# A selective scan on one core: pairs of states per instruction, B rows kept in SBUF, du in PSUM

### What is the reference?

```python
proj = hidden_states @ W_in.T
u, gate = jnp.split(proj, 2, axis=-1)
...
u = jax.nn.silu(jnp.transpose(x, (0, 2, 1)) + conv_b)      # D = 1024 channels
ssm_p = u @ Wx.T
dt, Bm, Cm = jnp.split(ssm_p, [R, R + N], axis=-1)          # N = 16 states
...
delta = jax.nn.softplus(dt @ Wdt.T + dt_bias)

def step(state, xs):
    d_t, B_t, C_t, u_t = xs
    dA = jnp.exp(d_t[..., None] * A)
    state = dA * state + (d_t * u_t)[..., None] * B_t[:, None, :]
    y_t = jnp.einsum('bdn,bn->bd', state, C_t)
    return (state, y_t)
...
y = jnp.swapaxes(ys, 0, 1) + u * D_param
y = y * jax.nn.silu(gate)
return y @ W_out.T
```

### What does the change do?

One instruction now covers two states (1024 elements). The first decay of the second state is zero, cleared once, so that one scan starts afresh there. All 16 rows of B and of C for a sequence are copied to SBUF, through one bank each in turn, most of them while the first block of that sequence (or the one before it) runs. du is copied to PSUM by TensorE once a block, and the B product reads it there. GpSimd makes the B product of two of eight pairs. The gate of a block is made in that block, from weights loaded block by block. The output product is split into groups of blocks whose parts are added to X one by one; two groups of channels of the second sequence are left for the end.

```diff
-GATE_AT = [GATE_FROM + q * (GATE_TO - GATE_FROM) // (NK * 4) for q in range(NK * 4)]
-POOL_N = (5, 13)
-WO_AT = [BU + 18 + 27 * (q // DC) + 3 * (q % DC) for q in range(TS_ * DC)]
+PER = NS // 2
+NQ = NK * PER
+BQ_ = DC * PER
+POOL_P = (3, 7)
+BY_POOL = [q for q in range(NQ) if q % PER in POOL_P]
+RANK = [sum(p % PER not in POOL_P for p in range(q)) for q in range(NQ + 1)]
+AHEAD = {q - (2 if q % BQ_ == PER - 1 else 4): q for q in BY_POOL}
+LAG = 2
+FRONT = 9
...
+for i, row in enumerate(ROWS):
+    if row[1] == 0 and i >= FRONT:
+        ROW_AT.setdefault(int((i - FRONT) * 0.7), []).append(i)
+    elif row[1] == 1:
+        j, f = divmod(i - 2 * NS, 4)
+        ROW_AT.setdefault(2 * (BQ_ - PER) + 3 + int(3.1 * j + 0.8 * f), []).append(i)
+WO_GROUPS = [(0, (0, 1, 2, 3)), (0, (4, 5, 6, 7)), (1, (0, 1, 2, 3)), (1, (4, 5))]
+WO_REST = (6, 7)
...
-                V.tensor_tensor(DB[:, m % 3, :], DU[:, m // NS % 2, :], bank(RANK[m] % 2), ALU.mult)\
+                if p == 0:
+                    dve.wait_ge(dup_done, k + 1)
+                if r >= 2:
+                    dve.wait_ge(scan_done, RANK.index(r - 1))
+                V.tensor_tensor(DB[:, r % 2], bank(0).unsqueeze(1).broadcast_to([P, 2, S]), BR[:, 2 * p:2 * p + 2, :], ALU.mult)\
                  .then_inc(dbu_done, 1)
...
-                if m >= 4:
-                    dve.wait_ge(g_done, m - 3)
-                V.tensor_tensor_scan(HS[:, m % 4, :], bank(2 + m % 3), db, 0.0, ALU.mult, ALU.add)\
+                if q >= HN:
+                    dve.wait_ge(g_done, q - HN + 1)
+                V.tensor_tensor_scan(HF_[:, q % HN, :], bank(2 + 2 * (q % 2), 2), db.rearrange("p n t -> p (n t)"), 0.0,
+                                     ALU.mult, ALU.add).then_inc(scan_done, 1)
...
+            for q in range(NQ):
+                k, p = q // PER, q % PER
+                if q + 1 < NQ:
+                    times_b(q + 1)
+                scan(q)
+                for a in ADD_AT.get(q, ()):
+                    g, t = divmod(a, TS_)
+                    add_scan(a, TS_ * WO_GROUPS[g][0] + t, bank(MISC))
+                if k >= 1 and p == 1:
+                    gate(k - 1)
+                if k + 1 < NK and p == 3:
+                    delta(k + 1)
...
+                G_.tensor_tensor(DBP, DU[:, k % 2, :].unsqueeze(1).broadcast_to([P, 2, S]), BR[:, 2 * p:2 * p + 2, :], ALU.mult)\
+                  .then_inc(dbp_done, 1)
...
+                G_.tensor_tensor(G[q % GN], HF_[:, q % HN, :], CR[:, 2 * p:2 * p + 2, :].rearrange("p n t -> p (n t)"), ALU.mult)\
+                  .then_inc(g_done, 1)
...
+            for q in range(NQ):
+                k, p = q // PER, q % PER
+                times_c(q)
+                if p == 2 and k:
+                    times_gate(k - 1)
+                if p == 5 and k + 1 < NK:
+                    times_u(k + 1)
+                if q in AHEAD:
+                    pool_times_b(AHEAD[q])
...
+                if q >= 2 and h == 0:
+                    act.wait_ge(scan_done, q - 1)
+                A.activation(psum[:, at_ + h:at_ + S], D[k % 2][:, h:S], ACT.Exp,
+                             scale=AC[:, NS * (k % DC) + n:NS * (k % DC) + n + 1]).then_inc(da_done, 1)
...
+                T.matmul(bank((2, 3, 6)[i % 3] if i < FRONT else MISC), PICK[:, n, :], CS if kind == "C" else BS,
+                         start=True, stop=True).then_inc(row_ps, 1)
...
+            def copy_du(k):
+
+                pe.wait_ge(du_done, k + 1)
+                if k:
+                    pe.wait_ge(dbu_done, RANK[PER * k])
+                T.matmul(bank(0), ident, DU[:, k % 2, :], start=True, stop=True).then_inc(dup_done, 1)
...
+            for q in range(NQ + LAG):
+                k, p = q // PER, q % PER
+                for h in range(2):
+                    u = 2 * q + h
+                    if q >= LAG:
+                        sum_states(q - LAG, h)
+                    if q < NQ and p == 0 and h == 1 and k + 1 < NK:
+                        delta_in(k + 1)
+                    if q < NQ and p in (4, 5):
+                        to_gate(k, 2 * (p - 4) + h)
...
+                    for i in ROW_AT.get(u, ()):
+                        row(i)
+                    for g, t, c in WO_AT.get(u, ()):
+                        out_group(g, t, c)
+                    if p == PER - 2 and h == 1 and k + 1 < NK:
+                        copy_du(k + 1)
...
+            transpose_ln(3, range(2))
+            for i, c in itertools.product(range(TS_), WO_REST):
+                if i == 0 and c == WO_REST[0]:
+                    pe.wait_ge(y_done, NK - 1)
+                if i == 0 and c == WO_REST[-1]:
+                    pe.wait_ge(y_done, NK)
+                out_scan(1, i, c, bank(2 + i), c == WO_REST[0], c == WO_REST[-1])
```

More of the change, by code:

```diff
@@ L101, with rows @@
 SP_ = 80
-UNITS = DC * NB * NS
-BU = DC * NS
 NK = DC * NB
-GATE_FROM, GATE_TO = 20, 112
-GATE_AT = [GATE_FROM + q * (GATE_TO - GATE_FROM) // (NK * 4) for q in range(NK * 4)]
-CROW_AT = {(0, n): n for n in range(4, NS)}
-CROW_AT.update({(1, n): BU - NS + 3 + n for n in range(NS)})
-POOL_N = (5, 13)
-BROW_AT = {(1, 0): BU + 3, (1, 1): BU + 4}
-BY_POOL = [m for m in range(UNITS) if m % NS in POOL_N]
-RANK = [sum(q % NS not in POOL_N for q in range(m)) for m in range(UNITS + 1)]
-WO_AT = [BU + 18 + 27 * (q // DC) + 3 * (q % DC) for q in range(TS_ * DC)]
+PER = NS // 2
[7 more added lines that the diff above has]
+FRONT = 9
+ROWS = []
+def rows():
+    r = [[("B", b, n) for n in range(NS)] for b in range(NB)]
+    c = [[("C", b, n) for n in range(NS)] for b in range(NB)]
+    ROWS.extend(c[0][0:2] + r[0][0:4])
+    for n in range(4, NS, 2):
+        ROWS.extend(r[0][n:n + 2] + c[0][n - 2:n])
+    ROWS.extend(c[0][NS - 2:])
+    for n in range(0, NS, 2):
+        ROWS.extend(r[1][n:n + 2] + c[1][n:n + 2])
+rows()
+ROW = {row: i for i, row in enumerate(ROWS)}
+ROW_AT = {}
+for i, row in enumerate(ROWS):
[6 more added lines that the diff above has]
+WO_REST = (6, 7)
+WO_TILES = [(g, t) for g in range(len(WO_GROUPS)) for t in range(TS_)]
+WO_FROM, WO_STEP = (70, 148, 200, 238), (10, 10, 8, 4)
+WO_AT = {}
+for g, t in WO_TILES:
+    for i, c in enumerate(WO_GROUPS[g][1]):
+        WO_AT.setdefault(WO_FROM[g] + WO_STEP[g] * t + 2 * i, []).append((g, t, c))
+ADD_AT = {}
+for g, t in WO_TILES:
+    ADD_AT.setdefault((WO_FROM[g] + WO_STEP[g] * t + 2 * len(WO_GROUPS[g][1]) + 1) // 2, []).append(TS_ * g + t)
+NADD = len(WO_TILES) + TS_
 NE, RR = 16, 64
@@ new lines, in build @@
+        CV = at(o, 2 * S).rearrange("p (k t) -> p k t", k=2)
+        G = [at(o, 2 * S), at(o + 2 * S, 2 * S), at(39460, 2 * S)]; o += 4 * S
+        assert o <= 39460
+        GN = len(G)
+        D = [at(40484, S), at(52321, S)]
+        WG = at(41000, 2 * EC * P).rearrange("p (k c n) -> p k c n", k=2, c=EC)
+        WO = at(42024, 4 * E).rearrange("p (c n) -> p c n", c=4)
+        SS, SQ, RMS, RES2 = (at(42024 + S * k, S, SP_) for k in range(4))
+        WB = at16(42024 + S, 2 * S, SP_).rearrange("p (k t) -> p k t", k=2)
@@ L298, in build @@
+        GT = at(50600, S)
+        CP = at(51240, DC * 7).rearrange("p (c n) -> p c n", n=7)
+        LW = at(51296, 1, SP_)
+        WD = at(51297, DI, RK)
+        CS = at16(52833, S, SP_)
         PICK = at16(small + 144, NS * P, SP_).rearrange("p (n m) -> p n m", n=NS)
[L299 to L303, removed]
+        MISC, YS, DT = 1, 6, 7
@@ L438, in _ @@
             sp.wait_ge(w3_tr, NH)
[L439 to L443, removed]
+            sp.dma_start(AC, acol).then_inc(ld_ac, 16)
+            wo = w_out.rearrange("(c p) n -> p c n", p=P)
+            for k in range(NK):
+                if k >= 2:
+                    sp.wait_ge(g_ps, k - 1)
+                c = k % DC
+                sp.dma_start(WG[:, k % 2], wi[:, :, DI + c * P:DI + c * P + P]).then_inc(ld_wg[k % 2], 16)
+                if k == 4:
+                    sp.wait_ge(bs_done, NB)
+                    sp.dma_start(WO, wo[:, 0:4, :]).then_inc(ld_wo, 16)
+                if k == 10:
+                    sp.wait_ge(wo_ps, TS_)
+                    sp.dma_start(WO, wo[:, 4:8, :]).then_inc(ld_wo, 16)
+                if k == 13:
+                    sp.wait_ge(wo_ps, 2 * TS_)
+                    sp.dma_start(WO, wo[:, 0:4, :]).then_inc(ld_wo, 16)
+                    sp.dma_start(BF, lora_b.rearrange("(c p) n -> p c n", p=P)).then_inc(ld_moe, 16)
+            sp.wait_ge(wo_ps, 3 * TS_)
+            sp.dma_start(WO, wo[:, 4:8, :]).then_inc(ld_wo, 16)
+            sp.wait_ge(dbu_done, RANK[NQ])
+            sp.wait_ge(dbp_done, len(BY_POOL))
             sp.dma_start(BW, base_w.rearrange("(c p) n -> p c n", p=P)).then_inc(ld_moe, 16)
@@ L799, in delta @@
                 dve.wait_ge(sp_done, k + 1)
[L800 to L812 removed]
+                V.tensor_tensor(D[k % 2], D[k % 2], bank(DT), ALU.add).then_inc(d_done, 1)
@@ L827, in gate @@
             def gate(k):
                 b, c = divmod(k, DC)
[L830 to L838, removed]
```

(163 more changed lines are left out.)

295 lines of the change are left out of this document (114 added, 181 removed).

### What did one profiled run look like?

The page is one execution under the profiler, slowest core; times in us unless marked ns, Lnnn a source line. Parts: engine busy times, 40 slices in busy tenths (PEclk is TensorE's granted clock), DMA queues, the critical chain, the costliest instruction groups (busy, mean ns, idle before and its releaser), DMA issues. The chain is left out here.

```text
span 1412.8 us, 13389 instructions
## 1 busy us (share of the span) xinstructions
PE 1202.0 (85%) x3932; PEld 505.4 (36%) x3932; DVE 1165.7 (83%) x1554; ACT 814.6 (58%) x1011; POOL 592.2 (42%) x598
## 2 busy tenths in 40 slices
PE   6778888888668898988798888999888888988998
PEld 4423333332333333433343233343233223325643
DVE  7878888885999999997677999999999999963311
ACT  1148888888798888984114866777744444411100
POOL 0276667653000000000000777888888888850000
PEclk9959999999888999999999999999989999998899
DMA  6000000000000000110100000000100000020000
GB/s 260 1 1 2 2 2 1 1 2 1 15 31 15 30 12 0 53 23 1 60 0 0 0 0 1 0 1 1 60 1 0 1 1 0 1 101 0 8 23 30
DMA packets 17271, 26.22 MB, mean 19 GB/s; under 512 B 7504, under 2 KB 7760, under 8 KB 16944
## 3 DMA queue, kind: packets, MB, share of 16 engines
q1 hardware_dynamic: 17200, 25.37, 5.3%
HBM read 23.13 MB, written 2.10 MB: 18 GB/s over the span
## 5 line engine op out<-in xcount | busy, mean ns | idle before, releaser
L1060 POOL TENSOR_TENSOR arena<-arena 128x512 f32<-128x512 f32 x256 | 325.5, 1282 | 70.5 <-DVE arena L824 66.3
L1617 PE MATMUL psum<-arena 128*128 128x512 f32 x512 | 281.1, 633 | 42.0 <-POOL arena L1060 40.0
L824 DVE TENSOR_TENSOR_SCAN arena<-psum,arena 128x512 f32<-128x512 f32 x256 | 308.6, 1210 | 4.0 <-ACT psum L1299 2.9
L1299 ACT ACTIVATE psum<-arena 128x512 f32<-128x512 f32 x256 | 175.5, 690 | 187.8 <-DVE arena L824 160.7
L1138 ACT ACTIVATE arena<-arena 128x1024 f32<-128x1024 f32 (+2 forms) x210 | 223.9, 1106 | 50.4 <-DVE arena L649 37.7
L649 DVE SCALAR_TENSOR_TENSOR arena<-arena 128x1024 f32<-128x1024 f32 (+2 forms) x182 | 207.0, 1188 | 0.0
L580 DVE TENSOR_REDUCE arena<-psum 128x1 f32<-128x512 f32 x256 | 169.6, 685 | 41.2 <-PE psum L1385 38.8
L1499 PE MATMUL psum<-arena 128*128 128x512 f32 (+1 forms) x352 | 166.5, 634 | 15.9 <-ACT arena L1173 15.9
L949 POOL TENSOR_TENSOR arena<-arena 128x4 f32<-128x4 f32 x8 | 8.9, 1115 | 395.0 <-DVE arena L473 395.0
L812 DVE TENSOR_TENSOR arena<-arena,psum 128x512 f32<-128x512 f32 x224 | 148.4, 663 | 11.7 <-PE psum L1610 10.4
L1089 ACT ACTIVATE arena<-psum 128x1024 f32<-128x1024 f32 x128 | 126.1, 1022 | 38.6 <-PE psum L1403 38.5
(11 more groups left out here) (164 smaller groups left out, 1627.2 us busy)
## 6 DMA issues: line engine op xcount, KB each, us to landing
arena<-w SPq DMA_DIRECT2D x20, 256.0 KB, 3.0
arena<-w_in SPq DMA_DIRECT2D x2, 2048.0 KB, 8.2
arena<-w SPq DMA_DIRECT2D x1, 2752.0 KB, 18.5
arena<-x SPq DMA_DIRECT2D x2, 1024.0 KB, 9.0
arena<-arena SPq DMA_DIRECT2D x128, 1.0 KB, 1.7
arena<-w_out SPq DMA_DIRECT2D x1, 2048.0 KB, 8.8
arena<-lora_b SPq DMA_DIRECT2D x1, 2048.0 KB, 8.5
out<-arena SPq DMA_DIRECT2D x8, 256.0 KB, 2.0
```

The costliest lines, as they stand in the source:

```text
L824: V.tensor_tensor_scan(HS[:, m % 4, :], bank(2 + m % 3), db, 0.0, ALU.mult, ALU.add)\
L1060: G_.tensor_tensor(G[:, m % GN, :], HS[:, m % 4, :], CR[:, n, :], ALU.mult).then_inc(g_done, 1)
L1299: A.activation(bank(2 + m % 3), D[:, k % 2, :], ACT.Exp, scale=AC[:, NS * (k % DC) + n:NS * (k % DC) + n + 1])\
L1617: T.matmul(bank(6 + k % 2), ident, G[:, m % GN, :], start=(n == 0), stop=(n == NS - 1)).then_inc(ysum, 1)
```

### How long did it take before?

| what | value |
|---|---|
| time, median of 3 runs | 1421.97 us (1421.07 to 1422.39) |
| profiled execution | 1414.59 us, span 1412.8 us |
| busy in the span | TensorE 85%, VectorE 83%, ScalarE 58%, GpSimd 42% |
| scans: first and last start | 781.0 us, 1254.8 us |
| first product of the router's logits | 1301.5 us |

### What was predicted before the run?

VectorE and GpSimd each need about 26 us a block, but the loop through du takes 28.4 us and bounds the steady blocks. Sum: 1422 - 8 + 12 - 21 = 1405 us, stated as 1400 us, range 1378 to 1418.

### Faster or slower?

The kernel now needs 1.8% more time.

The changed kernel takes 1448.45 us (median of 4 runs, 1445.64 to 1448.99) against 1422.18 us, a ratio of 1.0179 with a 95% interval of 1.0162 to 1.0197: 26 us slower, where 22 us faster was forecast.

What follows compares the result with a forecast made beforehand.

Steps and rivals of the forecast that it cites:

- 8 us off for sixteen paired blocks: Scan stage: steady blocks gain almost nothing, 0.2 to 1 us each, about 8 us together.
- 12 us on for the copies of the rows of B and C: First block and change of batch: 32 rows each copied through one bank in turn with the decays, charged 12 us.
- 21 us off for the shorter tail: After the last block: eight of 32 output products remain, about 8 us for 31.85; 3 us given back, 21 us left.
- the output product inside the scan stage is free: Scan stage: output products taken from the tail, where eight of 32 remain, were given no charge in the sum.
- The loop through du: Once a block: GpSimd's products, TensorE's copy of du, VectorE's B product and scan follow one another, 28.4 us.
- The strongest way to slower: Every block: row copies and just-in-time gates block TensorE's and ScalarE's queues, 2 us a block, 1432 us; slower had 0.10.

### Why was the prediction wrong?

The prediction was 1400 us, from 1405 us as a sum: 8 us off for sixteen paired blocks, 12 us on for the copies of the rows of B and C, 21 us off for the shorter tail, and nothing on for the output product that moves from the tail into the scan stage. The measured time was 1448.45 us against 1422.18 us.

**The main cause: waits in the engines' queues where the new work was put, in the last blocks and in the first, and not the pairs of states.** With the late output product spread out, the row copies cut to 64 of 512 columns (which leaves out work) and GpSimd's first B product of a sequence moved behind two C products, the kernel took 1421.09 us, the time of before (ratio 0.9993, 0.9977 to 1.0009), with the pairs in place. The largest of these parts by itself is the output product in the last blocks: with it spread out and 8 of its matmuls put back at the end, nothing left out, the kernel took 1436.43 us, 12 us less than the changed kernel.

**The step that failed first: that the output product inside the scan stage is free.** The prediction counted 24 of 32 matmuls as taken from the tail and charged the stage nothing. The tail did get shorter, by 15.0 us from the last scan to the logits (46.7 to 31.7 us; forecast 21). But every tile of the product uses one PSUM bank, and the next tile's first matmul waits for VectorE's add, which stands behind a scan of 2.28 us. In the late blocks a tile began in the very pair in which the tile before was added: TensorE stood up to 3.97 us, and delta's product, the sums and the add of u D stood behind it, up to 8.43 us on ScalarE. TensorE's granted clock, which fell during that wait to 0.50 (1.2 GHz) and stayed there from 1238.5 to 1246.2 us, made what stood behind it slower still: three products of two records each took 5.8 us, where three took 2.7 us at full clock earlier in the same block. The last four intervals between blocks took 111.1 us before, 133.5 us in the changed kernel and 112.9 us when the tiles had one pair more of room. With that edit the stage got 20.6 us shorter and the tail 6.8 us longer, as 8 matmuls more stood in it.

**The rows: 12 us were charged, about 20 lost where rows are copied.** Up to the end of the first block it was 14.7 us, at the change of batch 5.5 us. A row is a matmul of 0.4 to 0.6 us (the longer time at the lower clock) and a copy of 0.6 us through one bank, and they take turns. Copied in 64 columns instead of 512 the rows cost almost nothing at the change of batch (29.6 us for that interval, 34.5 in the changed kernel, 28.9 before), but only a part of the loss in the first block went (41.2 us between the first two du products instead of 46.8). What makes the rest is not shown: in the trace the copies stand behind decays, softplus and gate in ScalarE's queue, and TensorE runs at a clock of 0.50 from 791 to 806 us. GpSimd's wait of 16.7 us at its first B product looked like the culprit and was not: put behind the second C product, the time stayed at 1447.71 us.

**The loop through du: right in kind, and it left less than was counted.** The prediction said that the steady blocks (those without row copies or late output tiles) would gain 0.2 to 1 us, because du goes from GpSimd through TensorE to VectorE once a block, 28.4 us around. Eight of them had a mean of 29.5 us before, where three late blocks had given 28.6 for the forecast, and have 29.4 us after, though VectorE's instructions got shorter: the 8 us off were not there. GpSimd's product made earlier gave 5 us alone, as TensorE came to the copy 3.2 us after du was ready; with the copy also one pair earlier in TensorE's queue the kernel took 1428.18 us, 20 us less, and the waits for the copy fell from 47.2 to 11.1 us. Of these, 8.3 us came in the eight steady blocks, where the changed kernel had been no slower than before: there the loop hid a part of the gain of the pairs. The other 12 us came in the blocks with losses and in the second and third, so the late du was a part of those losses too.

**The strongest way to slower** was named, queues blocked by row copies and gates, at 2 us in every block, for 1432 us. For the rows the mechanism was right and its place was not: the steady blocks were not slower in the mean, and the blocks that lost, but for the third, had rows or late output products in them. The late output product was not among what could block a queue, and slower had a chance of 0.10.

What stays open: the 5.0 us in the third block (36.7 us against 31.7), the rest of the first block, the share of GpSimd's order when rows are narrow, what holds the second sequence's blocks at 28.6 us once du comes early, and what the early du and the spread output product give together, which no run tried.

### What carries over to other kernels?

When work is moved from the tail into a stage that looks busy but not full, write down for each piece what it waits for at the head of its queue, and what stands behind it: here a matmul that waited 4 us for a buffer held up the sums and delta's product behind it, and ScalarE stood 8.4 us. One buffer for a tile that another engine empties needs a whole turn of that engine between two tiles. And before instructions on the busiest engine are made cheaper, look for the loop that goes through all engines once a block: here the steady blocks stayed at 29.4 us with shorter instructions, until the loop was loosened (28.4 us).

### What did the runs show of the hardware?

- Twice the width costs less than twice the time: the scan 1210 to 2278 ns, VectorE's product from PSUM 663 to 1215 ns, GpSimd's product 1282 to 2377 ns (median 2353), so 142, 111 and 187 ns less than two narrow ones.
- TensorE's granted clock fell while it stood: after 5.33 us of idle time it was 0.50 (1.2 GHz) from 791 to 806 us in the changed kernel, and a row's matmul took 0.61 us there and 0.38 us once it was back at 1.00. Waits of TensorE made the work behind them slower.
- VectorE's add for delta, 128x512 with both operands in SBUF, took 0.66 to 0.69 us in four blocks of the kernel before, where no GpSimd product ran beside it, and 0.84 us, 1.42 us and, in ten blocks, 1.59 to 1.65 us where one did: it ended about 0.55 us behind the GpSimd product's end (start 960.28 us, 1.59 us long, the GpSimd product from 960.06 to 961.32). In the changed kernel, with one operand in PSUM, it took 657 to 687 ns in all 16 blocks, in most of them with a GpSimd product beside it. The Trainium skill, "SBUF — State Buffer", section "SBUF: two separate sides", says that a VectorE operation with two SBUF inputs and a GpSimd operation that reads SBUF exclude one another for a whole instruction; this trace agrees, with up to 0.99 us more, less than GpSimd's 1.27 us.
